# Moving the first rounding copy of the Q and K splits, and the first V loads, to other engines in a decoder's attention stage

## What was changed

The activation that made the first bf16 part straight from PSUM is taken out for both Q and K; ScalarE makes the float32 value alone. GpSimd's `split` (and VectorE's, for batch 2) begins with a copy that rounds the float32 value to the first part, and the wait for the last save of the parts goes with it. The V loads of batches 0 and 1 leave ScalarE's queue for SyncE's, behind the second `move_max` and the load of wo. The two memsets for each V buffer become one of the whole tail of the buffer.

```diff
--- before.py
+++ after.py
@@ -1446,8 +1446,8 @@
                                  nT[a * HC:(a + 1) * HC, :]).then_inc(n_in[c], 16)
 
             def load_v(b):
-                sp.wait_ge(h_pv, (b - 1) * HG)
-                sp.wait_ge(front.v_saved, 16 * (b + 1))
+                if b >= 2:
+                    sp.wait_ge(h_pv, (b - 1) * HG)
                 sp.dma_start(V[b % 2][:, 0:TT * VS * NH].rearrange("p (s e) -> p s e", s=TT)[:, :, 0:D],
                              front.v_dram[b].rearrange("p (s e) -> p s e", s=TT)).then_inc(v_in[b % 2], 16)
 
@@ -1476,6 +1476,9 @@
             move_max(0, 1)
             for dst, src in out_loads:
                 sp.dma_start(dst, src).then_inc(turn_got, 16)
+            sp.wait_ge(front.v_saved, 16 * B)
+            load_v(0)
+            load_v(1)
             load_ctx(4)
             save_k(2)
             save_q(2)
@@ -1530,6 +1533,7 @@
                                         ALU.add).then_inc(kr_made, 1)
 
             def split(value, parts, done):
+                link(nc.gpsimd.tensor_copy(parts[0], value))
                 link(nc.gpsimd.tensor_tensor(value, value, parts[0], ALU.subtract))
                 link(nc.gpsimd.tensor_copy(parts[1], value))
                 link(nc.gpsimd.tensor_tensor(value, value, parts[1], ALU.subtract))
@@ -1537,10 +1541,14 @@
 
             def split_k(b):
                 g.wait_ge(kb_made, b + 1)
+                if b >= 1:
+                    g.wait_ge(k_saved, 16 * b)
                 split(kb[:, :, :], [k_parts[:, :, a, :] for a in range(PARTS)], k_split)
 
             def split_q(b):
                 g.wait_ge(q_made, b + 1)
+                if b >= 1:
+                    g.wait_ge(q_saved, 16 * b)
                 split(QT[:, :, :], [q_parts[:, :, a, :] for a in range(PARTS)], q_split)
 
             def split_max(b, c):
@@ -1565,8 +1573,7 @@
                         in_=X[:, t, :], in_offset=None).then_inc(sent, 16)
 
             for q in range(2):
-                nc.gpsimd.memset(V[q][:, DK * NH:VS * NH], 1.0)
-                nc.gpsimd.memset(V[q][:, (VS + DK) * NH:], 1.0).then_inc(pads_set, 1)
+                nc.gpsimd.memset(V[q][:, DK * NH:], 1.0).then_inc(pads_set, 1)
             k_rope(2)
             split_max(0, 0)
             split_max(0, 1)
@@ -1609,11 +1616,9 @@
                 act.wait_ge(p_q, b + 1)
                 if b >= 1:
                     act.wait_ge(q_split, b)
-                    act.wait_ge(q_saved, 16 * b)
                 for c in range(DC):
-                    for to in (q_parts[:, c, 0, :], QT[:, c, :]):
-                        last = nc.scalar.activation(to, ps_m[1][:, c, :], ACT.Identity,
-                                                    bias=bq[:, c:c + 1], scale=SCALE)
+                    last = nc.scalar.activation(QT[:, c, :], ps_m[1][:, c, :], ACT.Identity,
+                                                bias=bq[:, c:c + 1], scale=SCALE)
                 last.then_inc(q_made, 1)
 
             def take_max(b, c):
@@ -1650,20 +1655,14 @@
                 act.wait_ge(p_k, b + 1)
                 if b >= 1:
                     act.wait_ge(k_split, b)
-                    act.wait_ge(k_saved, 16 * b)
                 for c in range(DC):
-                    for to in (k_parts[:, c, 0, :], kb[:, c, :]):
-                        last = nc.scalar.activation(to, ps_m[0][:, c, :], ACT.Identity, bias=bk[:, c:c + 1])
+                    last = nc.scalar.activation(kb[:, c, :], ps_m[0][:, c, :], ACT.Identity, bias=bk[:, c:c + 1])
                 last.then_inc(kb_made, 1)
 
             later = [(dst, src, route_in) for dst, src in route_loads]
             later += [(dst, src, ffn_in) for dst, src in ffn_loads] + [(dst, src, down_in) for dst, src in down_loads]
             ctx_v = dram["ctxT"].rearrange("b (c p) t -> b p c t", p=P)
             act.dma_start(ctxT[2][:, :, :], ctx_v[2]).then_inc(ctx_in[2], 16)
-            act.wait_ge(front.v_saved, 16 * 2)
-            for b in range(2):
-                act.dma_start(V[b][:, 0:TT * VS * NH].rearrange("p (s e) -> p s e", s=TT)[:, :, 0:D],
-                              front.v_dram[b].rearrange("p (s e) -> p s e", s=TT)).then_inc(v_in[b], 16)
             act.dma_start(ctxT[3][:, :, :], ctx_v[3]).then_inc(ctx_in[3], 16)
             def scale_rows(rows, factor):
                 return nc.scalar.activation(rows, rows, ACT.Copy, scale=factor)
@@ -1742,14 +1741,15 @@
                 nc.vector.memset(ones_bf[:, :], 1.0).then_inc(pads_set, 1)
                 nc.vector.memset(X[:, :, D + NE:XW], 0.0).then_inc(pads_set, 1)
 
-            q_chain = Chain(v, pads_set, PADS, 3)
+            q_chain = Chain(v, pads_set, PADS, 4)
 
             def split_q(b, step):
                 if step == 0:
                     v.wait_ge(q_made, b + 1)
+                    if b >= 1:
+                        v.wait_ge(q_saved, 16 * b)
                 if step < PARTS - 1:
-                    if step:
-                        q_chain.link(nc.vector.tensor_copy(q_parts[:, :, step, :], QT[:, :, :]))
+                    q_chain.link(nc.vector.tensor_copy(q_parts[:, :, step, :], QT[:, :, :]))
                     q_chain.link(nc.vector.tensor_tensor(QT[:, :, :], QT[:, :, :], q_parts[:, :, step, :], ALU.subtract))
                 else:
                     q_chain.close()
```

## What the kernel has to compute

```python
def _L0_xattn_ref(q, k, v, ...):
    q = _apply_rope(q)
    k = _apply_rope(k)
    Q = split_heads(q @ Wq_w.T + Wq_b)
    K = split_heads(k @ Wk_w.T + Wk_b)
    V = split_heads(v @ Wv_w.T + Wv_b)
    scores = jnp.einsum('bhqd,bhkd->bhqk', Q, K) / jnp.sqrt(jnp.float32(D_K))
    attn = jax.nn.softmax(scores, axis=-1)
    out = jnp.einsum('bhqk,bhkd->bhqd', attn, V)
    out = out.transpose(0, 2, 1, 3).reshape(B, S, D)
    return out @ Wo_w.T + Wo_b
```

## The kernel as it stood

| what | value |
|---|---|
| time, median of 3 | 1841.1 us (1840.77 to 1841.4) |
| profiled execution | 1840.77 us, span 1839.0 us |
| busy share of the span | PE 88%, DVE 78%, ACT 63%, POOL 67% |
| attention stage | about 911 to 1285 us |
| round 1159.39 to 1181.26 us, busy | PE 20.73, DVE 19.84, ACT 14.77, POOL 19.10 of 21.87 us, granted clock 1.00 |
| ACT, k_parts and kb, of one half | 476 and 483 ns, x28 each |
| ACT, q_parts and QT, of one half | 498 and 508 ns, x28 each |
| POOL memsets of V | 0.12 and 0.32 us each |

### Profiler output for the unedited kernel

One profiled execution on the slowest core, in us unless ns is written; L12 is line 12 of the kernel. 1 busy time (PEld: TensorE's weight loads), 2 busy tenths in 40 slices (PEclk: granted clock), 3 DMA queues, 4 the chain that ended last, 5 costly groups with the idle time before them and its releaser, 6 DMA issues. The chain is left out here.

```text
span 1839.0 us, 33182 instructions
## 1 busy us (share of the span) xinstructions
PE 1612.7 (88%) x9712; PEld 1053.9 (57%) x9713; DVE 1438.0 (78%) x2238; ACT 1166.0 (63%) x2734; POOL 1225.8 (67%) x894
## 2 busy tenths in 40 slices
PE   7788888888888888884679999998999999999997
PEld 5455554455555545452346666655876555555686
DVE  7899999999999999999768988986434444444488
ACT  4888888898888888886436666665223333333325
POOL 1999999999999999999655888864402333333300
PEclk9999999999999999997779999999999999999998
DMA  8646566544565664545247875642282222222262
GB/s 237 166 117 137 136 140 150 123 120 117 120 144 127 149 143 119 122 115 141 73 119 185 229 215 175 175 150 71 103 295 85 87 84 86 85 86 85 76 264 92
DMA packets 189614, 250.26 MB, mean 136 GB/s; under 512 B 25437, under 2 KB 124003, under 8 KB 187396
## 3 DMA queue, kind: packets, MB, share of 16 engines
q1 hardware_dynamic: 171076, 212.71, 44.3%
q0 software_dynamic: 9888, 27.80, 4.3%
q10 hardware_dynamic: 8512, 8.05, 1.5%
HBM read 179.88 MB, written 70.10 MB: 136 GB/s over the span
## 5 line engine op out<-in xcount | busy, mean ns | idle before, releaser
L802 DVE TENSOR_TENSOR_SCAN ps_h<-ps_h,inject 128x1024 f32<-128x1024 f32 x160 | 365.2, 2283 | 20.4 <-ACT ps_h L626 18.7
L401 POOL TENSOR_TENSOR inject<-common,bc_n 128x2048 f32<-128x2048 f32 x63 | 285.8, 4549 | 44.0 <-issue 44.0
L401 POOL TENSOR_TENSOR inject<-dx_n,bc_n 128x2048 f32<-128x2048 f32 x64 | 290.8, 4560 | 0.0
L626 ACT ACTIVATE ps_h<-common,a_neg 128x256 f32<-128x256 f32 x512 | 212.3, 462 | 77.3 <-DVE hc L815 67.7
L626 ACT ACTIVATE ps_h<-delta_n,a_neg 128x256 f32<-128x256 f32 x512 | 213.0, 461 | 32.9 <-DVE hc L815 25.3
L410 POOL TENSOR_TENSOR h_pool<-h_pool,bc_n 128x1024 f32<-128x1024 f32 x96 | 227.6, 2372 | 0.0
L1606 ACT ACTIVATE expT<-ps_t 128x512 f32<-128x512 f32 x256 | 149.0, 598 | 118.4 <-PE ps_t L2092 112.6
L802 DVE TENSOR_TENSOR_SCAN h_pool<-ps_h,inject 128x1024 f32<-128x1024 f32 x96 | 218.8, 2280 | 6.0 <-ACT ps_h L626 3.9
L1763 DVE TENSOR_REDUCE neg_max<-ps_s 128x2 f32<-128x512 f32 x256 | 172.6, 679 | 60.8 <-PE ps_s L2081 59.6
L2733 PE MATMUL ps_uh<-arena,s_xT 128*128 x440 | 210.5, 601 | 4.7 <-issue 4.6
L2437 POOL DMA_INDIRECT token_results<-common,e_y_row x82 | 80.0, 976 | 189.6 <-DVE common L2586 189.6
(11 more groups left out here) (347 smaller groups left out, 3590.3 us busy)
## 6 DMA issues: line engine op xcount, KB each, us to landing
common<-dup_rows SPq DMA_DIRECT2D x120, 256.0 KB, 5.8
bc_n<-bc_rows SPq DMA_DIRECT2D x64, 256.0 KB, 4.6
delta_n<-dup_rows SPq DMA_DIRECT2D x64, 256.0 KB, 4.4
dx_n<-dup_rows SPq DMA_DIRECT2D x64, 256.0 KB, 7.6
arena<-slot_rows SPq DMA_DIRECT2D x110, 136.0 KB, 2.1
arena<-token_results SPq DMA_DIRECT2D x8, 1536.0 KB, 18.7
dup_rows<-delta SPq DMA_DIRECT2D x32, 256.0 KB, 3.6
dup_rows<-dx SPq DMA_DIRECT2D x32, 256.0 KB, 3.8
```

The costliest lines, as they stand in the source:

```text
L401: nc.gpsimd.tensor_tensor(inject[:, at:at + 2, :, :], dx_n[c // 2][:, None, :, c % 2, :].to_broadcast([P, 2, JB, L]), bc_n[b % 2][:, 0, nq ...
L626: last = nc.scalar.activation(ps_h[k % 2][:, j, :], delta_n[c // 2][:, j, c % 2, :], ACT.Exp, scale=a_neg[:, c, nq, j:j + 1])
L802: nc.vector.tensor_tensor_scan(out.rearrange("p j t -> p (j t)"), ps_h[k % 2][:, :, :].rearrange("p j t -> p (j t)"), inject[:, k % RING, ...
```

## Forecast, written ahead of the run

GpSimd was taken to bound attention rounds 4 to 12. Terms 11.0 + 0.7 - 0.7 + 2.5 + 0.5 summed to +14 us, predicting 1854.5 us, range 1849 to 1859 us.

## Measured

The kernel now needs 0.69% more time.

| | before | after |
|---|---|---|
| time, median | 1840.05 us | 1852.55 us |
| ratio | | 1.0069, 95% interval 1.0055 to 1.0083 |
| span of the profiled execution | 1839.0 us | 1853.1 us |
| busy PE / DVE / ACT / POOL, whole span | 88 / 78 / 63 / 67% | 87 / 78 / 62 / 67% |

The change costs 12.5 us (10 to 15 us by the interval). The medians are of six executions each, made side by side; one of the changed kernel's took 2673.52 us at a mean granted clock of 0.553 and is left out of the ratio.

A forecast was written before the change was run, and what follows sets the result against it.

The forecast's parts named there:

- GpSimd sets the rounds 4 to 12: Attention rounds that split and scatter: GpSimd sets the pace, scatters 21.87 us apart, TensorE waiting 0.62 us for it.
- its rival: Attention rounds: TensorE and VectorE really set the round, GpSimd's wait only a tie; about 1840 us; same 0.04, faster 0.03.
- Two copies cost 1.38 us a round on the path: GpSimd in attention rounds: each copy delays the next instruction 0.69 us; round about 23.3 us, 8 rounds 11.0 us.
- Round 12, 0.7 us: Attention round b = 12: only the first copy stands ahead of the maxima, adding about 0.7 us.
- 0.7 us taken off for slack: Attention rounds: 0.7 us subtracted for a round in which GpSimd had a little slack.
- The start, 2.5 us for V and 0.5 us for the early copies: Start of attention: V comes near 943 us, net +2.5 us; copies in rounds 0 to 3 about 0.5 us more.
- ScalarE's relief: Four activations of about 0.48 us per round leave ScalarE, not the limit; at the start its queue comes 1.5 us sooner.

The follow-up runs named there:

- the V part alone: Kernel before with the first two V loads on SyncE behind the move of the maxima and one memset per V buffer: 1842.23 us, ratio 1.0013.

## Review

### Why the prediction was right

The main cause: GpSimd's in-order list is the longest of the engines' lists, by a little, in the attention rounds that both split and scatter, and the change put two copies on it. With the copies alone the kernel took 1852.7 us against 1840.35 (ratio 1.0072, 1.0056 to 1.0089), as much as the whole change (1.0069, 1.0055 to 1.0083), and the round grew from 21.9 to 23.5 us. With the copies confined to the first four rounds, where GpSimd has time to spare, it took 1841.36 us (ratio 1.0012, 0.9998 to 1.0026): the place of the copies makes the cost.

- **GpSimd sets the rounds 4 to 12: held in the changed kernel, nearly a tie in the kernel before.** The prediction read it from a list without idle time and a TensorE wait of 0.62 us for it. With GpSimd's list 1.9 us shorter (K in two parts) most rounds fell only to 21.64 us, and the time went from 1837.0 to 1836.11 us, a ratio of 0.9996 (0.9985 to 1.0007), which cannot be told from nothing. By one trace of each kernel, GpSimd's list was longer than the next limit by about a quarter of a microsecond. Both the theory and its rival (TensorE and VectorE set the round, and the change costs nothing) were near to each other in the kernel before; they part as soon as work is added, because only GpSimd's list grows.
- **Two copies cost 1.38 us a round on the path: mechanism right, size too low.** In the traces eight rounds grew by 12.67 us, 1.58 us each. The Q copy took 0.61 us as foreseen, but the K copy, right behind the scatters, had a median of 0.72 us; so the two copies with the gaps behind them took 1.50 us in the round that was looked at, which grew by 1.64 us. Why that copy is longer there was not tested. Most of the other 0.14 us is one instruction of the split of the maxima that took 0.79 us, where before another took 0.64 us.
- **Round 12, 0.7 us: right.** It measured 0.79 us to its middle. From there the difference between the traces goes from 13.8 to 12.9 and 14.1 and ends at 13.8 us.
- **0.7 us taken off for slack: wrong, and small.** No round from 4 to 11 gave any of it back; all grew by 1.4 to 1.7 us.
- **The start, 2.5 us for V and 0.5 us for the early copies: too high.** In the traces rounds 0 to 3 grew by 1.2 us together. TensorE does wait 4.88 us for V, whose first matmul starts at 942.15 us, near the 943 us that were forecast, but the V part alone cost at most 0.3% (1842.23 against 1840.35 us, ratio 1.0013, 0.9997 to 1.0028), and in its trace the delay was gone after round 1: later waits for VectorE went away, and the K projection's matmuls behind the stall ran in 2.92 in place of 3.75 us. That trace fell behind by 2.4 and 3.5 us in two later rounds, after waits for a DMA; the changed kernel's trace, with the same V loads, has neither. The copies confined to rounds 0 to 3 cost no more than that either (ratio 1.0012, 0.9998 to 1.0026), and GpSimd had idle time there: in the kernel before it waited 26.5 us for ScalarE's K, in four waits, between 935 and 1027 us.
- **ScalarE's relief: rightly nothing in the rounds that GpSimd sets, open at the start.** The prediction let it bring SyncE's queue forward by 1.5 us. The load of wo was issued 1.9 us sooner with the relief (937.48 against 939.39 us; the stage's first turn of the maxima was 0.8 us sooner too) and 0.1 us sooner with the V part alone (939.28 us). When ScalarE's freed time was filled with writes of no use, the later rounds stayed at 23.5 us; rounds 0 to 3 took 2.9 us longer in that trace, but the spans of the two traces are equal, so how much the relief gave there stays open.

The sum of 14 us is closer to the measured 12.5 us than its terms deserve. The eight full rounds were put at 11.0 - 0.7 = 10.3 us and grew by 12.67 us in the traces; the start was put at 3.0 us and grew by 1.2 us. That two errors of opposite sign nearly cancel is luck; that the loss lies in the rounds with scatters, through GpSimd's list, is not.

The Trainium skill, in GPSIMD Engine Reference, section 4.1 (Engine selection), advises VectorE for elementwise work and puts GpSimd at about half its speed for two inputs and near line rate for one. The traces agree on which engine is faster: at the same 128x512 shape the subtraction took 1.16 us on GpSimd and the like operation with two inputs 0.69 us on VectorE, 1.7 times, and the copy to bf16 0.61 and 0.43 us, 1.4 times. VectorE's lines, of the kernel before in its first stage:

```profile
896.90 0.69 DVE L848 TENSOR_TENSOR w_in<-w_in,bc_n 128x512 f32<-128x512 f32 x1
897.63 0.43 DVE L849 CAST bc_n<-w_in 128x512 bf16<-128x512 f32 x1
```

But the speed was not what decided here: two copies of 0.72 and 0.61 us replaced four activations of about 0.48 us, less busy time in all, and the kernel still got slower, by the place of the work.

### What to carry to other kernels

Read each engine's list in the stage where a change acts, not its share of the span: GpSimd was at 67% over the span and TensorE at 88%, yet work added to GpSimd was paid in full, while the same copies in rounds where it idled cost nothing that could be measured. Being the limit does not mean that relief pays: taking 1.9 us a round off GpSimd gained 0.3 us a round at most, since the next limit stood just below, and adding two copies of 1.33 us together cost 1.6 us. A stall of some microseconds at the start of a stage, ahead of the steady rounds, can vanish in waits that were there anyway; look at the same mark one round later before counting it.

### What the runs showed of the hardware

With only the V loads and memsets of the change in place, TensorE behind its 4.57 us wait for V was at the lower of its two clock levels (granted clock 0.50 from 941 to 945 us, that is 1.2 GHz), as the kernel before also was in that stretch (0.50) after its smaller waits. The kernel with the stall then ran without a gap and had 0.67 from 945 to 949 us, where the kernel before had 0.60, so the stall ahead of the work cost no more clock than the scattered waits did.

In steady work a wait was dearer. In the same trace TensorE waited 1.15 us for a DMA at 1005.47 us; the granted clock was 1.00 up to 1004 us and 0.50 from 1006 to 1009 us, where the kernel before, after a wait of 0.28 us at that place, had 1.00. After the waits of 0.99 and 0.68 us at 1105.83 and 1106.90 us the clock was 0.51 from 1108 to 1112 us, again against 1.00 in the kernel before, which had waited 0.84 us. These two places, waits included, cost 2.4 and 3.5 us. The changed kernel's two waits of 1.34 and 1.46 us a round for GpSimd left the granted clock at 1.00 (1145.66 to 1169.17 us).
